# Attention and a causal convolution: the out projection in three f32r products, and the convolution's tables and first slabs made earlier

**Profiler page.** How to read it: one execution, slowest core, us unless ns; L and a number is a source line. 1 busy time by engine, 2 the same in 40 slices (tenths; PEclk the granted TensorE clock), 3 DMA queues, 4 the chain that set the end, 5 groups by cost and what they waited for, 6 DMA issues and landing times. The chain is left out here.

```text
span 4325.7 us, 56947 instructions
## 1 busy us (share of the span) xinstructions
PE 4148.8 (96%) x18688; PEld 2982.9 (69%) x18688; DVE 2496.5 (58%) x2259; ACT 2850.3 (66%) x3905; POOL 2604.2 (60%) x1044
## 2 busy tenths in 40 slices
PE   6999999999999999999999999999999999999599
PEld 4776767667676767767676676767676676767398
DVE  4664655556555655656565565656555565656476
ACT  3775767667576766757576676757667675767265
POOL 3775757667575766757576675757567575757200
PEclk8999999999999999999999999999999999999799
DMA  3322333232333333233233323223332422332388
GB/s 98 83 69 59 89 83 93 64 92 66 73 80 78 93 74 83 69 77 85 64 93 74 83 69 93 73 70 84 78 89 62 104 69 59 88 83 54 117 277 270
DMA packets 285135, 385.34 MB, mean 89 GB/s; under 512 B 148915, under 2 KB 216115, under 8 KB 284726
## 3 DMA queue, kind: packets, MB, share of 16 engines
q1 hardware_dynamic: 284854, 381.57, 34.5%
HBM read 112.28 MB, written 67.11 MB: 41 GB/s over the span
## 5 line engine op out<-in xcount | busy, mean ns | idle before, releaser
L579 POOL TENSOR_TENSOR plo<-p,phi 128x1024 fp32r<-128x1024 f32 x1024 | 2598.9, 2549 | 1420.7 <-ACT phi L529 1408.6
L622 DVE TENSOR_REDUCE mrow<-misc 128x1 f32<-128x1024 f32 x1024 | 1214.8, 1217 | 1079.2 <-PE misc L373 1075.1
L527 ACT ACTIVATE p<-sc 128x512 f32<-128x512 f32 x2048 | 1110.6, 594 | 854.1 <-PE sc L410 612.4
L423 PE MATMUL pv<-phi,val 128*128 128x512 f32 x4096 | 1139.0, 400 | 41.5 <-issue 41.5
L529 ACT ACTIVATE phi<-p 128x1024 fp32r<-128x1024 f32 x1024 | 1086.3, 1061 | 32.5
L409 PE MATMUL sc<-quer,keys 128*128 128x512 f32 x2048 | 919.6, 449 | 22.3 <-issue 17.2
L423 PEld LDWEIGHTS pv<-phi,val 128*128 128x128 f32 x4096 | 768.6, 189 | 249.8 <-issue 76.1
L410 PE MATMUL sc<-quer,keys 96*128 96x512 f32 x2048 | 815.3, 398 | 0.0
L427 PE MATMUL pv<-plo,val 128*128 128x512 f32 x2048 | 648.3, 398 | 0.7 <-POOL plo L579 0.7
L373 PE MATMUL misc<-quer,keys 128*128 128x512 f32 x2048 | 596.2, 399 | 22.6 <-DMA keys<-lo 11.6
L409 PEld LDWEIGHTS sc<-quer,keys 128*128 128x128 f32 x2048 | 387.6, 189 | 200.4 <-issue 74.8
(11 more groups left out here) (66 smaller groups left out, 2648.8 us busy)
## 6 DMA issues: line engine op xcount, KB each, us to landing
keys<-hi SPq DMA_DIRECT2D x256, 256.0 KB, 3.1
quer<-mhi SPq DMA_DIRECT2D x256, 256.0 KB, 4.4
xb<-x SPq DMA_DIRECT2D x16, 2048.0 KB, 8.7
keys<-lo SPq DMA_DIRECT2D x128, 256.0 KB, 4.9
quer<-mlo SPq DMA_DIRECT2D x128, 256.0 KB, 3.7
xo<-x SPq DMA_DIRECT2D x64, 512.0 KB, 3.8
x<-xo SPq DMA_DIRECT2D x64, 512.0 KB, 5.0
xin<-x SPq DMA_DIRECT2D x16, 2048.0 KB, 14.2
```

Of the source, the lines that this page charges most:

```text
L423: pe.matmul(pv[:, half(h)], val[:, i, t, part, :], phi[:, t % NPHI, half(h)], start=(t == 0 and part == 0), stop=False)
L527: act.activation(p32[:, t % NP32, half(h)], sc[:, h, :], ACT.Exp, scale=SCALE).then_inc(s_p32, 1)
L579: pool.tensor_tensor(plo[:, t % NPLO, :], p32[:, t % NP32, :], phi[:, t % NPHI, :].bitcast(F32), ALU.subtract).then_inc(s_plo, 1)
L622: reduced = dve.tensor_reduce(mrow[:, q:q + 1], misc[:, k, :], AX.X, ALU.max)
```

**Old kernel.**

| | before |
|---|---|
| median of 3 runs (lowest to highest) | 4326.45 us (4325.39 to 4328.18) |
| profiled execution's own time | 4327.44 us |
| span of the profile | 4325.7 us |
| TensorE matmul busy | 4148.8 us (96%) |
| TensorE weight load busy | 2982.9 us (69%) |
| ScalarE busy | 2850.3 us (66%) |
| GpSimd busy | 2604.2 us (60%) |
| VectorE busy | 2496.5 us (58%) |

**Computes.**

```python
# x (16, 512, 1024) f32, mask and conv taps both from cond (16, 1024), Wq, Wo (512, 512), bias (1024)
xt = jnp.transpose(x, (0, 2, 1))
q = xt @ Wq.T
qh = q.reshape(B, T, 8, 64).transpose(0, 2, 1, 3)
scores = scale * jnp.einsum('bhqd,bhkd->bhqk', qh, qh)
logits = (scores * cmask + (1.0 - cmask) * -1e30) * rmask
attn = softmax(logits, axis=-1)
ctx = jnp.einsum('bhqk,bhkd->bhqd', attn, qh).transpose(0, 2, 1, 3).reshape(B, T, D)
x = x + jnp.transpose(ctx @ Wo.T, (0, 2, 1))
# depthwise causal conv along the 512 rows, 16 taps cond[:, None, :] per column, plus bias
y = conv_general_dilated(x, w, (1,), padding=[(K - 1, 0)], feature_group_count=1024) + bias
x = x + y
```

**Change tried.** The out projection, an f32 matmul until now, becomes three f32r matmuls: high weight by high context, high by low, low by high. Weights are split once at the start. The context is normalised in place and split per pair, the high part by ScalarE, the low part by VectorE. The reciprocals and the normalisation of the pair before move from steps (0, 5) to (1, 5) to steps (0, 2) to (0, 7), given as (head in the pair, step). To make room, `plo` has two buffers in place of four, `den` one in place of two, and both heads share the ones and zeros beside `val`. The convolution's masks are made at the start; its taps, bias and first slabs are loaded, and its first Toeplitz table is built, during the last out projection, in tiles laid over attention tiles that are free by then.

```diff
-NP32, NPHI, NPLO = 2, 4, 4
+NP32, NPHI, NPLO = 2, 4, 2
...
-REC_AT = {(0, 5): [0], (0, 6): [1], (0, 7): [2], (1, 0): [3], (1, 1): [4], (1, 2): [5], (1, 3): [6], (1, 4): [7]}
-NORM_AT = (1, 5)
+REC_AT = {(0, 2): [0], (0, 3): [1, 2], (0, 4): [3], (0, 5): [4, 5], (0, 6): [6], (0, 7): [7]}
+NORM_AT = (0, 7)
+SPLIT_AT = (1, 5)
...
+    def place_taps(self, dve, toep, h, g):
+
+        for w in range(2):
+            dve.tensor_scalar(toep[:, w, :, g * CH:(g + 1) * CH], self.taps[:, w, h * TH:(h + 1) * TH, :],
+                              self.group[:, g:g + 1], None, ALU.mult).then_inc(self.s_toep, 1)
...
+                sp.wait_ge(s_sc, 2 * KT * NH * B)
+                sp.dma_start(pre.taps_f32, taps_in).then_inc(pre.s_taps, 16)
+                for row in ROWS:
+                    sp.dma_start(pre.braw[row:row + 1], bias.rearrange("(o t) -> o t", o=1)).then_inc(pre.s_bias, 16)
+                load_slabs(sp, x1, 0, pre.xin[:], pre.s_in[0])
...
-                    pe.wait_ge(s_cnorm, PAIRS * (prev_b + 1))
+                    pe.wait_ge(s_ct_lo, PAIRS * (prev_b + 1))
                 for k in range(PAIRS):
-                    last = pe.matmul(out, wo[:, k, m * P:(m + 1) * P], ct[:, k, half(h)],
-                                     start=(k == 0), stop=(k == PAIRS - 1))
+                    w_hi, w_lo = wo_hi[:, k, m * P:(m + 1) * P], wo_lo[:, k, m * P:(m + 1) * P]
+                    pe.matmul(out, w_hi, ct_hi[:, k, half(h)], start=(k == 0), stop=False)
+                    pe.matmul(out, w_hi, ct_lo[:, k, half(h)], start=False, stop=False)
+                    last = pe.matmul(out, w_lo, ct_hi[:, k, half(h)], start=False, stop=(k == PAIRS - 1))
...
+            def split_context(b, p):
+
+                act.wait_ge(s_cnorm, pair(b, p) + 1)
+                if p == 0 and not (isinstance(b, int) and b == 0):
+                    act.wait_ge(s_xo, 2 * DT * b)
+                act.activation(ct_hi[:, p, :], ca[:, p % 2, :], ACT.Copy).then_inc(s_ct_hi, 1)
...
-                dve.tensor_tensor(ct[:, p, :], ca[:, p % 2, :], den[:, p % 2, :], ALU.mult).then_inc(s_cnorm, 1)
+                dve.tensor_tensor(ca[:, p % 2, :], ca[:, p % 2, :], den[:], ALU.mult).then_inc(s_cnorm, 1)
+
+            def context_low(b, p):
+                dve.wait_ge(s_ct_hi, pair(b, p) + 1)
+                dve.tensor_tensor(ct_lo[:, p, :], ca[:, p % 2, :], ct_hi[:, p, :].bitcast(F32), ALU.subtract).then_inc(s_ct_lo, 1)
...
                                 if (i, t) == NORM_AT:
                                     normalise(*before(b, p))
+                                if (i, t) == SPLIT_AT:
+                                    context_low(*before(b, p))
...
-                for item in PHASES["end"]["out"]:
+                context_low(B - 1, PAIRS - 1)
+                for n, item in enumerate(PHASES["end"]["out"]):
+                    if n == 0:
+                        tap_table()
                     residual("end", B - 1, "out", item, B - 1)
+                    if n == 0:
+                        tap_triangles()
+                    elif n < 5:
+                        for g in range(2):
+                            pre.place_taps(dve, pre.toep[:], 0, 2 * n - 2 + g)
+                    elif n == 5:
+                        bias_rows()
```

**Outcome.** New time over old: 1.018, so slower.

The changed kernel takes 4405.64 us in the median of 4 runs (4402.22 to 4407.23), against 4326.49 us before (4325.39 to 4328.18): 1.018 times as long, 95% interval 1.0165 to 1.0195, or 79 us more. The profiled execution took 4405.0 us, its span is 4403.3 us. The time lies inside the range of the prediction; the rise is 79 us where 36 us were forecast.

A forecast was written before the change was run, and what follows sets the result against it. The prediction took TensorE to bound the attention. From 4326 us it subtracted 85 (products) and 19 (conv), added 145 (waits), subtracted 15 (absorbed) and added 10 (rounding): 4362 us, range 4285 to 4415.

The forecast's parts named there:

- Slower, because VectorE's queue grows ahead of the maxima: First head of a pair: reciprocals before the last two row maxima exceed about 0.5 us slack; slower, chance 0.68.
- The delay: three reciprocals of 0.935 us, 2.8 us a pair and 145 us in all: Reciprocals at steps 2 and 3 of first heads make TensorE stand some 2.3 us in 63 pairs: 145 us.
- The place of the wait: TensorE stands at the transpose of the maxima, or, in the projection's pair, at the bank they free: 2.3 us.
- 15 us absorbed in other gaps: About 15 us of TensorE's added waiting should disappear into gaps that the second heads have now.
- 10 us for ScalarE's extra rounding: The extra ScalarE rounding at step 5 of the second head adds perhaps 10 us.
- 85 us for the products: Out projection: three f32r matmuls replace two f32 half-passes, 0.167 us less for each of 512 products: 85 us.
- 19 us at the conv: Conv start: tables, bias and slabs made before save 21 us, minus 2 us for context splitting and crowded VectorE.

**Why the prediction was wrong.**

The main cause of the 79 us is VectorE's queue ahead of the last three row maxima of a first head (steps 3 and 4). TensorE needs those maxima, works in order, and waited 186 us for them in place of 31 us. Two parts of the change made that queue longer, and each costs nearly the whole rise when it alone is put into the kernel before: the early reciprocals 79 us (4410.42 against 4330.99, a single run), two buffers for GpSimd's low part in place of four 72 us (4402.72). With both delays taken out of the changed kernel (three reciprocals left out, GpSimd held back by a single-column subtraction) it took 4202.30 us against 4332.78 before: 130 us of savings that the two delays outweigh. With only one of them taken out the change is already faster: by 36 us without the three reciprocals, by 64 us with GpSimd held back.

- **Slower, because VectorE's queue grows ahead of the maxima.** Right as to the queue, and shown by the runs. In the stretch from VectorE's masked high part (step 2) to the last maximum (step 4) it needed 7.97 us before and 11.73 us after.
- **The delay: three reciprocals of 0.935 us, 2.8 us a pair and 145 us in all.** This step failed. The reciprocals alone lengthen the stretch by 1.61 us, mainly since the masked subtraction behind them falls from 2.31 to 1.49 us, and the waits for maxima by 63 us, not 145. What the prediction left out is as large: with two buffers GpSimd begins its subtraction 0.06 us ahead of VectorE's subtraction for the low part of the queries, and that one then takes 3.43 us in place of 1.22 us. Two buffers alone lengthen the stretch by 2.17 us and the waits by 71 us. 1.61 + 2.17 = 3.78 us is what the changed kernel shows, 3.76 us. The cut from four buffers to two stood in the diff and was priced at nothing.
- **Luck in the sum.** The waits grew by 155 us, close to the 145 forecast, but from two causes in place of one. Even the sign is owed to the second cause: with the reciprocals at their new steps and GpSimd held back, the kernel is 64 us faster than before.
- **The place of the wait.** The prediction had it at the transpose of the maxima, and in the pair with the out projection at the bank that the same maxima free. The latter is so (29.9 us, 15 times). But 135.7 us (67 times) stand at the product that needs the bank of the maximum of step 3, one step ahead of the transpose, which has 19.0 us. Two buffers alone put 82.7 us at that product; the reciprocals alone put 35.6 us at the transpose and 43.8 us into the out projection.
- **15 us absorbed in other gaps, 10 us for ScalarE's extra rounding.** Neither shows. No wait for that rounding appears among TensorE's waits inside the attention, and with both delays out the kernel ended below its expected time.
- **Left out: the clock.** The mean granted clock fell from 0.990 to 0.983. With levels of 1 and 0.5 that is 2 x 0.010 x 4326 = 87 us at half rate before and 2 x 0.017 x 4403 = 150 us after. By this estimate 63 us more at half rate lose up to 32 us of work.
- **The savings: 85 us for the products, 19 us at the conv.** The way into the conv is 20.4 us shorter. In the last out projection an f32 half pass follows the next every 0.429 us in the kernel before, and an f32r matmul every 0.234 us in the changed one, so 512 products save 512 x (2 x 0.429 - 3 x 0.234) = 80 us, a little under the forecast. The sum of both kinds is 100 us. The 130 us of the kernel without the delays hold 20 us more from maxima that come earlier than before (31 us of waits down to 11); the mean clock of 0.991 would explain about 5 of the remaining 10 us, and the rest is not attributed.

The account closes for the changed kernel: 155 us of waits and up to 32 us of clock, less 100 us, is at most 87 us, and 79 us were measured. Against the forecast rise of 36 us that is 25 us more waiting (155 against 145 - 15), up to 32 us of clock and 4 us less saved, less the 10 us of the rounding. The two delays cost more together than apart: 79 + 72 - 100 would be 51 us. Their waits together are 155 us and not 63 + 71 = 134 us, and the loss to the clock is larger too: the reciprocals alone (mean clock 0.985) bring some 45 us more at half rate, the two buffers alone (0.990) almost none.

**What to carry to other kernels.**

Add up the queue of the engine that feeds the bottleneck, stage by stage, up to the result that the bottleneck needs: VectorE, 58% busy, was late where it mattered. When a buffer count changes, look at which engine starts first afterwards: here an order decided by less than 0.1 us decided 2.2 us, in 63 of 64 heads. A tiny instruction ahead of the other engine's work tests whether such an order is the cause.

**What was not expected of the hardware.**

VectorE's subtraction of two 128x1024 f32 tensors took 1.22 us where it started first and 3.43 us where GpSimd's subtraction of the same size had begun 0.06 us earlier. It ended 1.1 us after GpSimd's first subtraction, of 2.4 us, was over, as if it had only begun then; the next GpSimd subtraction was late in turn (the two took 5.70 us). In all runs here it was slow in every head in which a GpSimd subtraction was under way when it started, and in no other. The Trainium skill, "SBUF — State Buffer", section "SBUF: two separate sides", says that VectorE, with two SBUF inputs, and GpSimd take a pair of ports as an exclusive lock, and that the one which starts second is fully blocked until the other's instruction ends. The traces agree: 3.43 us behind GpSimd, 1.22 us ahead of it, in place or not.

Why two buffers let GpSimd start 0.08 us sooner after ScalarE's rounding (0.16 us before, 0.08 us after, and again 0.08 us with two buffers alone) stays open. The edit touches the count that GpSimd waits for before it reuses a buffer, and the size of the tile; no run separates the two.

After a wait of 2.18 us TensorE's granted clock was 0.83 on average over the next 10 us, a mix of 2.4 and 1.2 GHz, so such a wait can be paid again in slower matmuls. It does not have to be: after a wait of 2.15 us some 60 us earlier the clock stayed at 1.00. Over the attention of the changed kernel, with 67 waits of about 2 us at that product, the trace shows 28 stretches at half rate, 96 us in all; in the kernel before there is none between 57 and 4005 us. With two buffers alone, where the waits for maxima reached at most 1.3 us, there are two such stretches, and the mean clock stayed at 0.990, as before. What decides which waits are followed by one is not shown.
